# The attention's first four batches, transposed and projected to queries and keys in the last steps of the graph convolution

### Which function is being tuned?

```python
def _L0_gnn_ref(h, adj, ...):                 # two layers of:
    a = softmax(h @ h.T / sqrt(384)) * adj
    attn = a / (a.sum(-1) + 1e-10)
    ctx = (attn*upper) @ (h@wl.T + bl) + diag(attn)*(h@ws.T + bs) + (attn*lower) @ (h@wr.T + br)
    h = relu(layernorm(ctx) * g + beta)

x = _layernorm(x + _L0_gnn_ref(x, adj, ...))  # x1

def _L1_gnn_ref(x, attn_bias, ...):           # attn_bias is adj
    q, k, v = (split_heads(x @ w + b) for w, b in ((wq, bq), (wk, bk), (wv, bv)))
    attn = softmax(q @ k.T * dh**-0.5 + attn_bias[:, None])
    x = _rmsnorm(x + (attn @ v) @ wo + bo, alpha1, gamma1)
    return _rmsnorm(x + silu(x @ w1 + b1) @ w2 + b2, alpha2, gamma2)

x = _layernorm(x + _L1_gnn_ref(x, adj, ...))
```

### What was edited?

Places that both stages use are allocated ahead of both: the split transposes, queries and keys of the first group, the half masks and five semaphores with them. The graph convolution's raw weights and one of its pairs of wide operands lie in the same places. SyncE loads x1 of batches 0 to 3 into places of the graph convolution that are no longer read. TensorE transposes them in the last half steps, and runs the six products around and after its last context product. ScalarE and VectorE split the transposes in the last half step, and ScalarE moves the six products out between the steps of the tail. The ring that was loaded with batches 0 to 3 at the stage's end is now loaded with 4 to 7. The attention begins with four value products and four transposes (batches 4 to 7), in PSUM banks of their own, and then goes to its first scores.

```diff
 # graph convolution, SyncE
+                    if n.static and n.t == n_batch:
+                        sp.wait_ge(s_hi[0], n_batch)
+                        sp.wait_ge(s_lo[0], n_batch)
+                        sp.wait_ge(s_hs, N_HALF - 3)
+                        for p in range(2):
+                            sp.wait_ge(s_free[p], 16 * (LeadIn.BATCHES // 2 + 1))
+                        for b in range(LeadIn.BATCHES):
+                            to, done, _ = lead_x(b)
+                            sp.dma_start(to, x1[b]).then_inc(done, 16)
...
-                    sp.dma_start(x_in[t % RING][:, :], x1[t % RING]).then_inc(s_x1_in[t % RING], 16)
+                    sp.dma_start(x_in[t % RING][:, :], x1[LeadIn.BATCHES + t % RING]).then_inc(s_x1_in[t % RING], 16)
 # graph convolution, ScalarE
+                def lead_hi(b, bank):
+                    act.wait_ge(lead.s_t, b + 1)
+                    act.activation(lead_part(lead.wide_hi, b), lead_bank(bank)[:, 0:D].rearrange("p (k n) -> p k n", k=KC),
+                                   ACT.Copy).then_inc(lead.s_t_hi, 1)
+
+                def lead_keep(p):
+
+                    act.wait_ge(lead.s_qk, p + 1)
+                    a, c = divmod(p, KC)
+                    if p < N_PROD - 1:
+                        e = act.activation((lead.q, lead.k)[a][:, c, :], lead_bank(p), ACT.Identity, bias=b_qk[:, a, c:c + 1])
+                    else:
+                        act.wait_ge(lead.s_half, 2 * W)
+                        for w in range(W):
+                            e = act.activation(lead.k[:, c + w, :], lead_bank(p), ACT.Identity,
+                                               bias=lead.half_bias[:, w:w + 1], scale=lead.half_mask[:, w:w + 1])
+                    e.then_inc(lead.s_qk_sb, 1)
...
                     if not n.first:
                         attention_hi(n.no - 1)
+                    if n.last:
+                        lead_hi(0, 0)
...
+                    if n.last:
+                        lead_hi(1, 1)
+                        lead_hi(2, 0)
+                        lead_hi(3, 1)
...
                 attention_hi(N_HALF - 1)
+                act.wait_ge(s_bqk, N_BQK)
+                act.wait_ge(s_alo, (3 + 1) * KC)
+                lead_keep(0)
                 variance(N_HALF - 2, 0, 1, n_batch - 2)
                 norm(N_HALF - 2, 0, 1, n_batch - 2)
+                lead_keep(1)
                 outer_norm(last_ring, 1)
                 variance(N_HALF - 1, 1, 1, n_batch - 1)
+                lead_keep(2)
                 norm(N_HALF - 1, 1, 1, n_batch - 1)
+                lead_keep(3)
                 outer_norm(last_ring, 2)
+                lead_keep(4)
+                lead_keep(5)
                 outer_norm(last_ring, 3)
 # graph convolution, VectorE
...
+                    if n.last:
+                        lead_lo(0, 0)
                     scores_max(n)
...
-                    if makes_shift(n):
+                    if makes_shift(n) and not n.last:
                         outer_shift(n.batch(-5))
                     edges(n)
...
                     denominator(n)
+                    if n.last:
+                        lead_lo(1, 1)
+                        lead_lo(2, 0)
+                        lead_lo(3, 1)
+                        outer_shift(n.batch(-5))
...
                 attention_lo(N_HALF - 1)
+                lead_halves()
                 residual(n_batch - 3, n_batch - 3, 16 * ((n_batch - 3) // RING + 1))
 # graph convolution, TensorE
+                def lead_product(p):
+                    if p == 0:
+                        pe.wait_ge(lead.s_t_lo, LeadIn.BATCHES)
+                    wait(pe, lead.s_qk_sb, p - 1)
...
+                    for k in range(KC):
+                        pe.matmul(lead_bank(p), hi[:, k, c], lead.wide_hi[:, k, cols], start=(k == 0), stop=False)
+                        pe.matmul(lead_bank(p), hi[:, k, c], lead.wide_lo[:, k, cols], start=False, stop=False)
+                        mm = pe.matmul(lead_bank(p), lo[:, k, c], lead.wide_hi[:, k, cols], start=False, stop=(k == KC - 1))
+                    mm.then_inc(lead.s_qk, 1)
...
                 loop(pe, half)
-                context(N_HALF - 1, 1)
+                lead_product(0)
+                context(N_HALF - 1, 1, lead_product)
+                for p in range(2, N_PROD):
+                    lead_product(p)
 # attention, TensorE
+                def value_product(j):
+                    c = slice(j.sub * S, (j.sub + 1) * S)
+                    for k in range(KC):
+                        mm = three_passes(pe, v_bank(j), (xT_hi[j.par][:, k, c], xT_lo[j.par][:, k, c]),
+                                          (wv_hi[:, k, :], wv_lo[:, k, :]), k == 0, k == KC - 1)
+                    mm.then_inc(s_v, 1)
...
                 def step(n):
+                    if n.no == 0:
+                        pe.wait_ge(s_t_lo, PERIOD)
+                        pe.wait_ge(s_v_sb, GB)
...
+                for l in lead_items():
+                    value_product(l)
+                    input_transposes(l.plus(GB))
                 steps(step)
```

More of the change, by code:

```diff
@@ L41, in load_qk_biases, with __init__, sb, sem @@
                          allow_slow_non_contiguous=True).then_inc(s_bqk, 16)
+class LeadIn:
+    BATCHES = 4
+    def __init__(self, nc, to, S, D, H):
+        KC = D // 128
+        W = H // QUARTERS
+        def sb(name, shape, dt=F32):
+            return to.enter_context(nc.sbuf_tensor(name, shape, dt))
+        def sem(name):
+            return to.enter_context(nc.semaphore(name))
+        self.wide_hi = sb("k_wide_hi", [128, KC, S + D + S], F32R)
+        self.wide_lo = sb("k_wide_lo", [128, KC, S + D + S], F32R)
+        self.space = sb("k_space", [128, 2 * KC + 1, self.BATCHES * S])
+        self.q, self.k = self.space[:, 0:KC, :], self.space[:, KC:, :]
+        self.half_mask = sb("k_half_mask", [128, W])
+        self.half_bias = sb("k_half_bias", [128, W])
+        self.s_half = sem("b_s_half")
+        self.s_t, self.s_t_hi, self.s_t_lo = sem("b_s_t"), sem("b_s_t_hi"), sem("b_s_t_lo")
+        self.s_qk, self.s_qk_sb = sem("b_s_qk"), sem("b_s_qk_sb")
 def phase_graph_conv(nc, ident, exponent, x_ring, x1_out, s_free, s_x1_in, x, x_T, adj, w_gcn, rows_gcn, x1,
-                     w_attn, w_split, bqk, b_qk, s_bqk, n_batch, S, D, H):
+                     w_attn, w_split, bqk, b_qk, s_bqk, lead, n_batch, S, D, H):
     KC = D // 128
@@ L65, in phase_graph_conv @@
         masks = sb("a_masks", [128, 3, S])
-        w_raw = [sb(f"a_w_raw{m}", [128, KC, D]) for m in range(3)]
+        raw_space = lead.space[:, :, :].rearrange("p c n -> p (c n)")
+        w_raw = [raw_space[:, m * KC * D:(m + 1) * KC * D].rearrange("p (k n) -> p k n", k=KC) for m in range(3)]
         neg_row_mean = [[sb(f"a_neg_row_mean{l}{m}", [128, KC]) for m in range(4)] for l in range(N_LAYER)]
-        wh_hi = [sb(f"a_wh_hi{l}", [128, KC, S + D + S], F32R) for l in range(N_LAYER)]
-        wh_lo = [sb(f"a_wh_lo{l}", [128, KC, S + D + S], F32R) for l in range(N_LAYER)]
+        wh_hi = [lead.wide_hi, sb("a_wh_hi1", [128, KC, S + D + S], F32R)]
+        wh_lo = [lead.wide_lo, sb("a_wh_lo1", [128, KC, S + D + S], F32R)]
         w_rs_hi = [[sb(f"a_w_hi{l}{m}", [128, KC, D], F32R) for m in (R, SELF)] for l in range(N_LAYER)]
@@ L159, in __init__ @@
                 self.lead_out = self.static and t >= n_batch
+                self.last = self.static and t == n_batch + 1
                 steady = i * (2 * RING) + (2 * off - 2 + layer)
@@ L215, in means_ready @@
             if (l, m) in MEANS_ACT:
-                eng.wait_ge(s_mean_act, MEANS_ACT.index((l, m)) + 1)
+                eng.wait_ge(s_prepared, MEANS_ACT.index((l, m)) + 1)
             else:
@@ L288, in piece, with lead_x, lead_bank, lead_part @@
             return [(raw, hi, lo)] if m >= 2 else list(zip(head_parts(raw, H), packed_parts(hi, H), packed_parts(lo, H)))
+        W = H // QUARTERS
+        N_PROD = 2 * KC
+        def lead_x(b):
+            if b < 2:
+                return xT_in[b][:, :, :].rearrange("p k n -> p (k n)"), s_xT[b], 16 * (n_batch // 2 + 1)
+            return rows[0][:, b - 2, :], s_rows[0], 16 * 3
+        def lead_bank(i):
+            return (p_lrl[:, 0, :], p_T[:, :])[i % 2]
+        def lead_part(part, b):
+            return part[:, :, b * S:(b + 1) * S]
         with nc.Block() as block:
@@ L486, in row_means @@
                                            accum_out=neg_row_mean[l][m][:, k:k + 1])
-                    e.then_inc(s_mean_act, 1)
+                    e.then_inc(s_prepared, 1)
                 def weights_centred(l, m):
@@ L614, in rows_centred @@
                     if (l, 3) in MEANS_ACT:
-                        dve.wait_ge(s_mean_act, MEANS_ACT.index((l, 3)) + 1)
+                        dve.wait_ge(s_prepared, MEANS_ACT.index((l, 3)) + 1)
                     else:
@@ L730, in outer_shift, with lead_lo, lead_halves @@
```

(131 more changed lines are left out.)

22 lines of the change are left out of this document (8 added, 14 removed).

### Where does the old version spend its time?

How to read it: one execution, slowest core, us unless ns; L and a number is a source line. 1 busy time by engine, 2 the same in 40 slices (tenths; PEclk the granted TensorE clock), 3 DMA queues, 4 the chain that set the end, 5 groups by cost and what they waited for, 6 DMA issues and landing times. The chain is left out here.

```text
span 2418.3 us, 47017 instructions
## 1 busy us (share of the span) xinstructions
PE 2346.1 (97%) x15904; PEld 2135.3 (88%) x15904; DVE 1511.0 (62%) x3759; ACT 1130.1 (47%) x2678; POOL 1067.9 (44%) x1201
## 2 busy tenths in 40 slices
PE   7999999999999969999999999889999999999997
PEld 6899999999999968889989998679999999999996
DVE  7777777777777754555555555645555555555555
ACT  5665666666666644555555555522222222222222
POOL 4866666666666640222222222323333343333434
PEclk9999999999999989999999999989999999999999
DMA  4111111111111121222222222221111111111110
GB/s 158 48 46 53 47 51 50 48 51 46 53 44 53 40 81 39 67 67 67 67 67 67 67 64 69 87 105 40 53 39 43 55 46 52 39 39 55 46 43 27
DMA packets 107018, 137.68 MB, mean 57 GB/s; under 512 B 12432, under 2 KB 103696, under 8 KB 106896
## 3 DMA queue, kind: packets, MB, share of 16 engines
q1 hardware_dynamic: 106896, 136.04, 17.9%
HBM read 98.25 MB, written 37.75 MB: 56 GB/s over the span
## 5 line engine op out<-in xcount | busy, mean ns | idle before, releaser
L1580 ACT ACTIVATE c_hid<-c_p_f,c_b_col 128x512 f32<-128x512 f32 x192 | 132.4, 690 | 510.0 <-PE c_p_f L1719 504.1
L1626 DVE CAST c_hid_hi<-c_hid 128x512 fp32r<-128x512 f32 x192 | 103.8, 540 | 316.9 <-ACT c_hid L1580 316.9
L1736 PE MATMUL c_p_f<-c_w_hi,c_hid_hi 128*128 128x384 f32 x768 | 258.7, 337 | 4.1 <-DVE c_hid_lo L1628 4.1
L391 POOL TENSOR_TENSOR a_hlr_lo<-a_hlr,a_hlr_hi 128x384 fp32r<-128x384 f32 x256 | 257.8, 1028 | 10.9 <-ACT a_hlr_hi L520 10.9
L1737 PE MATMUL c_p_f<-c_w_lo,c_hid_hi 128*128 128x384 f32 x768 | 258.5, 337 | 0.0
L1738 PE MATMUL c_p_f<-c_w_hi,c_hid_lo 128*128 128x384 f32 x768 | 258.1, 336 | 0.0
L1717 PE MATMUL c_p_f<-c_xT_hi,k_w_hi 128*128 128x512 f32 x576 | 231.7, 402 | 1.2 <-DVE c_xT_lo L1612 1.2
L1528 POOL TENSOR_TENSOR c_r_rms<-c_mean_sq,k_exponent 128x1 f32<-128x1 f32 x64 | 49.2, 769 | 405.5 <-DVE c_mean_sq L1645 405.5
L1719 PE MATMUL c_p_f<-c_xT_hi,k_w_lo 128*128 128x512 f32 x576 | 227.8, 395 | 0.0
L1718 PE MATMUL c_p_f<-c_xT_lo,k_w_hi 128*128 128x512 f32 x576 | 226.4, 393 | 0.0
L398 POOL TENSOR_TENSOR a_rstd<-a_var,k_exponent 128x1 f32<-128x1 f32 x128 | 70.4, 550 | 258.7 <-ACT a_normed L527 257.6
(11 more groups left out here) (201 smaller groups left out, 6876.5 us busy)
## 6 DMA issues: line engine op xcount, KB each, us to landing
x_scratch<-k_x_out SPq DMA_DIRECT2D x128, 192.0 KB, 2.2
c_x_in<-x_scratch SPq DMA_DIRECT2D x32, 768.0 KB, 4.5
k_x_ring<-x_scratch SPq DMA_DIRECT2D x68, 192.0 KB, 2.5
a_xT_in<-in_x_T_dram SPq DMA_DIRECT2D x64, 192.0 KB, 2.4
k_x_ring<-in_x_dram SPq DMA_DIRECT2D x64, 192.0 KB, 2.9
b_x_res<-x_scratch SPq DMA_DIRECT2D x64, 192.0 KB, 2.8
out_dram<-c_o_out SPq DMA_DIRECT2D x64, 192.0 KB, 1.9
a_adj_in<-in_adj_dram SPq DMA_DIRECT2D x64, 64.0 KB, 1.8
```

Of the source, the lines that this page charges most:

```text
L391: pool.tensor_tensor(hlr_lo[:, m, :], hlr[:, m, :], hlr_hi[:, m, :].bitcast(F32), ALU.subtract).then_inc(done, 1)
L1736: pe.matmul(p_f2[b][:, 0:D], hid_hi[par][:, c], w2_hi[:, f, :], start=(f == 0), stop=False)
```

### How long did it take before?

| what | value |
|---|---|
| time, median of 3 runs (lowest to highest) | 2419.35 us (2417.95 to 2420.59) |
| the profiled execution's own time, and its span | 2420.09 us, 2418.3 us |
| TensorE busy over the span | 2346.1 us, 97% |
| VectorE, ScalarE, GpSimd busy over the span | 62%, 47%, 44% |
| TensorE busy, 840 to 870 us | 30.0 of 30 us, granted clock 1.00 |
| 870 to 880 us | 8.72 of 10 us, granted clock 1.00 |
| 880 to 890 us | 2.09 of 10 us, granted clock 0.67 |
| 890 to 900 us | 2.79 of 10 us, granted clock 0.50 |
| 900 to 910 us | 7.07 of 10 us, granted clock 0.64 |
| 910 to 920 us | 8.81 of 10 us, granted clock 1.00 |
| 940 to 960 us | 20.0 of 20 us, granted clock 1.00 |

### Faster or slower?

Run time went down by 0.73%.

The changed kernel took 2401.28 us (median of four runs, 2399.05 to 2405.14) beside 2419.48 us before: a ratio of 0.9927, 95% interval 0.9913 to 0.9941, or 18.2 us less. The profiled execution of after took 2405.14 us, the longest of its four, so its trace shows less of the gain than the median: 2420.09 - 2405.14 = 14.95 us.

What follows compares the result with a forecast made beforehand. The prediction held that TensorE idles in the graph convolution's tail and the attention then keeps it full, so earlier first scores move the end: 22.8 - 2.5 - 3.5 = 16.8 us less, 2402.5 us, range 2398 to 2409.

Steps and rivals of the forecast that it cites:

- The sum: Whole kernel: 22.8 us taken out, less 2.5 us and 3.5 us given back, a gain of 16.8 us.
- 22.8 us out of the lead-in: Attention before its first logits: 21.8 us of products, transposes and load wait go, plus about 1 us between products.
- 2.5 us for the low clock: Attention's lead-in: values and transposes stay partly at low clock, much of it formerly hidden by the removed 4.44 us.
- the first product: Start of the attention's lead-in: the first query/key product with its transposes cost 4.44 us (902.93 to 907.37), taken out.
- 3.5 us to the tail: Graph convolution's tail: splits and half masks before the residual add 2.5 us, the last two evictions 1 us.
- the last evictions ahead of the last normalisation: End of the graph convolution's tail: the last two evictions stand before that normalisation and add 1 us.
- The other side: Tail: low clock, products about 3.9 us each, ScalarE waits, tail grows 16 us, ending at 2422 us; slower given 0.02.

### Why was the prediction right?

**The main cause.** TensorE stood idle while the graph convolution's last steps ran on the other engines, and the change gives it the six query and key products of the first group to do there. With the products and their evictions alone put back behind the stage's end, the kernel took 2415.12 us instead of 2401.28: 13.84 of the 18.2 us gained. The products then took 15.04 us ahead of the values, behind 10.55 us of idle TensorE; with the change the ten us from 880 on are filled to 9.79 us, where they had 2.09. In a second set of runs the whole gain was 15.3 us (2418.59 to 2403.28), so the products' share is most of it by either, but not known to the microsecond.

**The rest.** With the loads of batches 4 to 7 put back as well, it stayed at 2415.40 us. The 4.4 us that remain against the kernel before are put down, by what is left over, to the transposes that are done when the attention begins and to the new order of its lead-in. The loads cost nothing while the products hide them, and something once the products are gone from there: put back alone, they cost 8.6 us by medians (6.6 us against the changed kernel's later runs), of which the trace shows 3.73 us as the wait itself. So the parts of this change don't have prices of their own; moving the products made the load's wait visible, and moving the load paid for that.

**The sum, term by term.** The prediction counted to the first logits, VectorE's step behind the first scores. It took 22.8 us out of the lead-in for products, transposes and waits and gave back 2.5 us for the low clock, so 20.3 us; by the traces, from the attention's first TensorE instruction to its first logits, 33.02 us (895.84 to 928.86) became 14.70 us (897.47 to 912.17), 18.32 us less. That is 2.0 us too much taken out; in a second profile (896.39 to 912.23) it is 3.1 us. The 22.8 us also counted the transposes of batch 4 at 902.93 (0.56 us) as part of the first product, though the changed kernel makes them in its lead-in all the same. The prediction added 3.5 us to the tail; by the traces the attention's first TensorE instruction came 1.63 us later, in the second profile 0.55 us, and in the first 0.45 us of it, not 1, was the last evictions ahead of the last normalisation. That is 1.9 to 3.0 us too much added. The two misses cancel, and the first logits come 16.69 us earlier, 16.63 us in the second profile, beside 16.8 us in the sum: the mechanism was right, but the closeness of that number is luck. The sum gave 2402.5 us for a measured 2401.28, and the range of 2398 to 2409 us held all four runs and the six later ones (2399.87 to 2406.94).

**What was mis-sized.** The prediction had no stop of TensorE ahead of the first scores; the profile of after has one of 3.07 us. That stop is VectorE's order (four value evictions behind four splits): with each value eviction moved ahead of the split that follows it, the stop was 1.17 us and no low clock followed. The prediction also placed the low clock inside the lead-in only. In the profile of after it comes back behind that stop, and the first scores and the products behind them run at half the clock: of 17.60 us at the first scores (927.55 to 909.95) 15.24 us are left at the second (935.13 to 919.89). The profiled run, 2405.14 us, is the longest of the four; how much of this the shorter ones have was not seen.

**The other side.** It was that TensorE falls to the low clock within the tail and ScalarE then waits for each product. In the profile of after the granted clock is 1.00 from 880 to 890 us and a product takes 2.04 us (887.82 to 889.86): TensorE is busy for 9.79 of these 10 us, so the products leave no long idle stretch there. With the products put back, the same ten us had a clock of 0.57.

### What carries over to other kernels?

Where a stage ends in a chain of small steps, look for work of the next stage whose input has long been written, and give it tiles that exist in both stages; its price is the time it took at the start of the next stage, the low clock that it started with included. Then look again at what that work had been hiding: here loads that cost nothing while the products stood at the start of the next stage cost 8.6 us, by medians, once the products were gone from there. Price such parts together: undone one at a time they cost 13.8 and 8.6 us, together 14.1 us, of a gain of 18.2.

### What did the runs show of the hardware?

The granted clock fell from 1.00 to 0.50, the 1.2 GHz level, after stops that were short, and not always at the same point. In the changed kernel TensorE stood 3.37 us; the value products behind it started at the full clock (0.41 us for the first matmul) and fell to half at about 898.8 us, 1.3 us later. In a second profile of the same kernel, the same stop was followed by half clock at once:

```profile
896.39 0.66 PE L1152 MATMUL b_p_x<-k_wv_hi,k_wide_hi 128*128 128x384 f32 x1 [3.37 <-PEq L333]
```

In the kernel with the products put back, the clock fell right behind a stop of 2.12 us: a matmul of 384 columns took 0.52 us, where 0.33 us is the full clock.

```profile
881.29 0.59 PE L927 MATMUL a_p_ctx<-a_hlr_hi,a_aT_hi 128*128 128x384 f32 x1 [2.12 <-POOL a_hlr_lo L443]
881.68 0.52 PE L928 MATMUL a_p_ctx<-a_hlr_lo,a_aT_hi 128*128 128x384 f32 x1
```

In the kernel before, a stop of 2.29 us at the same place left it full (0.33 us), and the next one, of 1.89 us, was followed by half (0.53 us). Behind the stop of 1.17 us, with the value evictions moved ahead, it stayed at 1.00. The Trainium skill, page "TensorE: Matmul & The Clock Gate", section "What's actually happening", says that the clock is held at 1.2 GHz when the engine has been idle and rises to 2.4 GHz when it has been busy; the traces agree: kept busy with matmuls that nobody reads, TensorE held 1.00 from 895 to 915 us. The spread of the times was 3.4 us there, beside 7.1 us.
